# Query and key stacks filled tile to tile on chip, and six expert units moved, in a fused image and text block

## The chip, the cores and the metric

One core of one Trainium2 chip runs the whole program in one launch. The metric is the device time of an execution in microseconds, from three runs of the kernel before. The profile is that of one further execution.

## The reference, cut to what matters

Eight batch items go through the same block. For each item an attention-free mixer makes 256 rows from the image, 128 text rows are looked up, and the 384 rows of 256 features (16 heads of 16) go through self-attention with a relative position term in a band of nine positions, and then through eight experts, all of which are computed and weighted per row.

```python
h = _L0_tok_ref(x, ...)                                  # 8 x 256 x 256
h = concatenate([h, _L0_txt_ref(x_txt, W_E)], axis=1)    # 8 x 384 x 256
h = h + _L0_attn_ref(_layernorm(h), ...)
h = h + _L0_ffn_ref(_layernorm(h), ...)

# in the attention
q = shape((hidden_states @ Wq + bq) * SCALING)
k = shape(hidden_states @ Wk + bk)
attn_weights = einsum('btd,bsd->bts', q, k) + _rel_to_abs(rel_logits)
attn_probs = softmax(attn_weights)

# in the experts
h = silu(einsum('btd,edi->beti', x, Wg)) * einsum('btd,edi->beti', x, Wu)
out = einsum('bte,betd->btd', weights, einsum('beti,eid->betd', h, Wd))
```

## The kernel before

**Rounds.** `schedule` writes one order of steps that all engines follow, each with its own part of a step. Round 0 does the attention of item 0 and prepares the weights; rounds 1 to 7 do the attention of item b and, between its steps, the experts of item b-1 (`rounds`: round 0 is unrolled, 1 to 6 are a loop, 7 is unrolled); a last round has only the experts of item 7. Engines run free of each other but for semaphores, so an engine's order is fixed by the program and its pace by what it waits for.

**Expert units.** The experts of one item are 48 units in a fixed order: `gate` and `up` tiles (12 TensorE instructions in the trace, in line L924) and `down` products (L945, in two parts per expert, 8 and 4 instructions in the trace). After an `up` VectorE makes the product `hT` (L1375), after a `down` it adds the weighted result to `res` (L1387). The tables `FILL_MIX`, `FILL_MAXIMA`, `FILL_NEGATE` and `FILL_OUT` say how many units TensorE takes behind each attention step; they are there to fill the time in which it would wait. The units come in the same order always, so a number that grows in an early step moves every later unit forward.

**A round, stage by stage.** (1) The mixing stage: `mix_in` to `turn_norm`. VectorE computes here both the router of the experts and the norms of the next item; `turn_norm` turns the normed rows on TensorE (L666) and `project_qk` multiplies them by the query and key weights (L750). (2) The stacking stage: query and key, in float32, are each split into three bf16 parts of 128 x 768 (`parts`, 1536 bytes a partition): ScalarE casts the first (L1002), VectorE takes the rest (L1209), casts the second (L1211) and subtracts for the third (L1213). In `project_rel` SyncE writes the six parts to memory (`d_parts`, L568) and reads them back twelve times, six into the query stack `q_st` and six into the key stack `k_st` (L573); in each copy sixteen partitions, eight apart, take 12,288 bytes each. A row of the stack, a partition's slot n, holds part `Q_PART[n]` or `K_PART[n]`; with six slots one bf16 product gives the score to float32 accuracy. Between them SyncE writes the position logits (`d_band_t`, L584) and reads them back as a band (`band_t`, L600). VectorE turns the first two heads of the band (L1228, `band_h`), ScalarE the others (L1023). (3) The maxima stage: 24 steps `maxima(n)`, each two score tiles and their band on TensorE (L790, L798) and a reduction on VectorE (L1233), with nine expert units between. (4) `negate`: the negative maxima go back into two rows of `q_st`. (5) `attend`, 24 steps: scores, band, exponential, values. (6) The out stage: `turn_outputs`, `turn_attn`, `turn_weights`, `rel_values`, with the last expert units of the item, and then `residual` (L895) of the next round, which waits for all of them.

**Queues.** All these transfers are issued by SyncE on one queue, in program order; each is split over the sixteen DMA engines. `store`, `fetch` and the window reads of the out stage are on that queue too. GpSimd's part (roots of the norms, the windows of the band) is not touched.

**Scratch.** `Z` is one array of 8192 words a partition in which every stage has its zones. Before, the six parts lie at 0 to 2304, then `qf`, `kf`, `rel_log`, `rel_log_b`; `band_h` lies at 0 to 3264, over the parts, `qf` and `kf`. Hence the waits in `maxima` at n = 0: ScalarE and VectorE wait for `k_out`, the end of the writes of the parts to memory, and TensorE waits for `stacked`.

Of the kernel before, what the change touches and what calls it, by code (L numbers as in the profile page):

```python
# [81 lines left out]
            ("norm_stats", 2), ("router_pick", 1), ("turn_norm", 2), ("project_qk", 0),  # L82
            ("project_rel", 1), ("project_v", 14)]
# [3 lines left out]
FILL_NEGATE = 3  # L87
FILL_OUT = [("turn_outputs", 3), ("turn_attn", 6), ("turn_weights", 1), ("rel_values", 1)]
# [17 lines left out]
def fusion_block(nc, a, out):  # L106
# [11 lines left out]
    def sig(name, n, unit=1, first=0):  # L118
        return Signal(sem(name), n, unit, first)

    with ctx:
# [63 lines left out]
        def zone(start, *dims, rows=P):  # L185
# [3 lines left out]
            if len(dims) > 1:  # L189
# [9 lines left out]
        qf, kf = zone(2304, KT, T), zone(3072, KT, T)  # L199
        rest = zone(4928, KT, T)  # L200
        rel_log = zone(3840, TT, RJ)
        parts = [Z[:, at:at + KT * T // 2].bitcast(BF16).rearrange("p (m t) -> p m t", m=KT)
                 for at in range(0, 6 * KT * T // 2, KT * T // 2)]
# [18 lines left out]
        rel_log_b = Z[:, 4272:4272 + TT * RJ // 2].bitcast(BF16).rearrange("p (i r) -> p i r", i=TT)  # L222
# [16 lines left out]
        d_parts = nc.dram_tensor("d_parts", [6, P, KT, T], BF16, kind="Internal").ap()  # L239
# [38 lines left out]
        q_out, k_out = sig("q_out", 3, 16), sig("k_out", 3, 16)  # L278
        stacked = sig("stacked", 2 * SLOTS + 1, 16)
# [173 lines left out]
        def _(sp):  # L453
# [108 lines left out]
            def project_rel(b):  # L562
# [15 lines left out]
                part_out(0, proj_act, 3, q_out)  # L578
                part_out(1, split, 2, q_out)
                part_out(2, split, 3, q_out)  # L580
                part_out(3, proj_act, 6, k_out)
# [5 lines left out]
                part_out(4, split, 5, k_out)  # L587
                part_out(5, split, 6, k_out)

                if later(b):  # L590
                    sp.wait_ge(sc_pe.sem, sc_pe.at(b - 1, ITEMS))
                else:
                    sp.wait_ge(pool_consts, 8)
# [961 lines left out]
```

## Time and profile before

| what | value |
|---|---|
| median of three runs | 1241.84 us (1238.32 to 1251.61) |
| profiled execution, span from its first to its last instruction | 1241.0 us |
| TensorE busy (matmul) | 1023.4 us, 82% |
| VectorE busy | 751.7 us, 61% |
| ScalarE busy | 451.2 us, 36% |
| mean granted TensorE clock | 0.949 |
| moved by DMA | 87.87 MB |
| writes of parts to memory (`d_parts`) | 48 transfers of 192 KB |
| reads into `q_st` and `k_st` | 48 and 48 transfers of 192 KB |

Times of the profile count from the first instruction. A round of the loop is 143.4 us long; the one looked at below begins its mixing stage near 600 us and ends at 743.4. A row of a timeline gives the start, the duration, the engine, the line, the operation, its tiles, and in square brackets how long the engine was idle before it and what ended that idle time. SPq rows are transfers as they are issued, not as they land. A row of a window table gives a stretch, the busy time of each engine in it, the granted TensorE clock, the share of the sixteen DMA engines that is busy, and the rate in GB/s.

### The profile page before, as it was taken

Reading aid. Unit: us, or ns where it says so; the run is one execution under the profiler, and the core shown is the slowest. Engines: PE = TensorE matmul, PEld = TensorE weight load, DVE = VectorE, ACT = ScalarE, POOL = GpSimd, SP = SyncE. Lnnn points to the kernel's source line nnn. Section 1 sums busy time; section 2 is a strip of 40 time slices with the busy share of each in tenths; the row PEclk is TensorE's granted clock in tenths of the full one; section 3 lists DMA queues with packets and bytes.
Section 4 is the critical chain, followed back from the end, with each engine's and each line's share of the span. In section 5 each row is a group of like instructions: output and inputs, shape, how many; then the busy total and the mean of one; then the engine's idle time right before and its main releaser. Section 6 shows DMA issues by size and latency. Waiting matters only on the chain.

```text
span 1241.0 us, 16784 instructions
## 1 busy us (share of the span) xinstructions
PE 1023.4 (82%) x5668; PEld 745.0 (60%) x5668; DVE 751.7 (61%) x1605; ACT 451.2 (36%) x651; POOL 242.6 (20%) x262
## 2 busy tenths in 40 slices
PE   5446689879898898878898798888898888987798
PEld 4221378628785477636786287745786277762687
DVE  5466364865568556774648655675658746486443
ACT  1134313472235522453134723355124631247211
POOL 4258120040200311031200402013200312004000
PEclk9677799989999999999999999999999899998899
DMA  5394206302081203602062111802044020620100
GB/s 159 120 232 145 40 5 177 62 10 57 6 211 30 39 18 89 148 10 52 4 180 59 31 34 35 202 10 39 18 146 92 10 52 5 180 60 14 40 1 13
DMA packets 96962, 87.87 MB, mean 71 GB/s; under 512 B 67281, under 2 KB 85074, under 8 KB 95090
## 3 DMA queue, kind: packets, MB, share of 16 engines
q1 hardware_dynamic: 96524, 86.24, 28.2%
q0 software_dynamic: 384, 1.05, 0.3%
q8 instruction: 17, 0.28, 0.1%
q14 instruction: 37, 0.30, 0.1%
HBM read 60.35 MB, written 26.92 MB: 70 GB/s over the span
## 4 chain that ended last, share of the span: by engine, by line
PE 34%; issue 23%; DVE 19%; DMA 9%; SPq 5%; ACT 5%; POOL 4%; POOLq 0%; DVEq 0%; ACTq 0%
PE S L924 10%; DMA k_st<-d_parts 6%; DVE maxima L1233 5%; PE S L945 5%; SPq L573 4%; PE S L855 4%; PE S L838 4%; DVE S L1254 3%; PE S L790 3%; PE S L750 3%; ACT scratch L1045 3%; DVE res L1387 2%; PE S L666 1%; DMA txt_row<-in_L_txt_W_E,txt_idx 1%; DMA w_d<-in_L_ffn_Wg 1%
## 5 line engine op out<-in xcount | busy, mean ns | idle before, releaser
L1506 POOL TENSOR_TENSOR bands<-scratch,one 64x432 f32<-64x432 f32 x128 | 119.2, 931 | 529.0 <-ACT scratch L1045 523.4
L1082 ACT ACTIVATE silu<-S 128x384 f32<-128x384 f32 x128 | 62.9, 491 | 371.4 <-PE S L924 260.2
L1233 DVE TENSOR_REDUCE maxima<-S 128x2 f32<-128x768 f32 x192 | 172.7, 951 | 27.3 <-PE S L798 26.2
L945 PE MATMUL S<-w_d,hT 128*128 128x256 f32 x768 | 182.7, 382 | 1.5 <-DVE hT L1375 0.7
L1254 DVE TENSOR_TENSOR S<-S,bands 64x144 f32<-64x144 f32 x384 | 154.4, 402 | 48.1 <-PE S L838 37.5
L1045 ACT ACTIVATE scratch<-S 128x768 f32<-128x768 f32 x192 | 155.4, 811 | 60.4 <-DVE S L1254 45.1
L790 PE MATMUL S<-k_st,q_st 128*128 128x384 bf16 x384 | 102.7, 334 | 65.3 <-DVE maxima L1233 37.1
L945 PEld LDWEIGHTS S<-w_d,hT 128*128 128x128 f32 x768 | 142.4, 190 | 21.7 <-issue 2.3
L1375 DVE TENSOR_TENSOR hT<-silu,S 128x384 f32<-128x384 f32 x128 | 70.7, 552 | 118.6 <-PE S L924 96.9
L838 PE MATMUL S<-q_st,k_st 128*128 128x384 bf16 x384 | 99.9, 360 | 41.7 <-ACT scratch L1045 37.9
L838 PEld LDWEIGHTS S<-q_st,k_st 128*128 128x128 bf16 x384 | 25.8, 100 | 135.3 <-ACT scratch L1045 99.4
L790 PEld LDWEIGHTS S<-k_st,q_st 128*128 128x128 bf16 x384 | 37.6, 98 | 113.8 <-DVE maxima L1233 55.4
L1387 DVE SCALAR_TENSOR_TENSOR res<-S,wgt,res 128x256 f32<-128x256 f32 x168 | 75.4, 479 | 39.3 <-PE S L945 39.1
L1023 ACT ACTIVATE scratch<-scratch 128x816 bf16<-128x816 bf16 x56 | 92.6, 1699 | 15.4 <-DMA scratch<-d_band_t 15.4
L855 PE MATMUL S<-scratch,v_one 128*17 128x384 f32 x768 | 86.2, 534 | 12.4 <-ACT scratch L1045 12.3
L924 PE MATMUL S<-x_hi,wu_hi 128*128 128x384 f32 x256 | 72.3, 364 | 23.5 <-DVE hT L1375 23.5
L798 PE MATMUL S<-scratch,ident_b 128*128 128x132 bf16 (+1 forms) x384 | 85.8, 224 | 0.0
L924 PE MATMUL S<-x_hi,wg_hi 128*128 128x384 f32 x256 | 78.4, 387 | 0.0
L666 PE MATMUL S<-ident,scratch 128*128 128x128 f32 (+1 forms) x196 | 30.2, 294 | 45.3 <-DVE scratch L1127 28.4
L924 PE MATMUL S<-x_hi,wg_lo 128*128 128x384 f32 x256 | 66.7, 342 | 0.0
L924 PE MATMUL S<-x_lo,wg_hi 128*128 128x384 f32 x256 | 66.7, 342 | 0.0
L924 PE MATMUL S<-x_lo,wu_hi 128*128 128x384 f32 x256 | 66.6, 342 | 0.0
(167 smaller groups left out, 1510.7 us busy)
## 6 DMA issues: line engine op xcount, KB each, us to landing
bands<-d_band_s SPq DMA_DIRECT2D x16, 864.0 KB, 8.8
scratch<-d_band_t SPq DMA_DIRECT2D x8, 1632.0 KB, 8.2
d_parts<-scratch SPq DMA_DIRECT2D x48, 192.0 KB, 1.9
q_st<-d_parts SPq DMA_DIRECT2D x48, 192.0 KB
k_st<-d_parts SPq DMA_DIRECT2D x48, 192.0 KB
d_band_w<-bands SPq DMA_DIRECT2D x32, 240.0 KB, 3.8
out<-scratch SPq DMA_DIRECT2D x8, 384.0 KB, 2.6
x_in<-in_x SPq DMA_DIRECT2D x8, 256.0 KB, 3.3
```

The costliest lines, as they stand in the source:

```text
L790: pe.matmul(S[:, bank, PAD:PAD + T], q_st[:, h, i * P:(i + 1) * P], k_st[:, h, :], start=True, stop=False, skip_group_check=True)
L798: mm = pe.matmul(S[rows, bank, at + w0:at + w1], ident_b[rows, rows], band_h[rows, i, h, w0:w1], start=False, stop=True, skip_group_check= ...
L838: mm = pe.matmul(S[:, 2 * (n % 3) + l, PAD:PAD + T], k_st[:, h, i * P:(i + 1) * P], q_st[:, h, :], start=True, stop=True)
L855: mm = pe.matmul(S[32 * l:32 * l + VC, 6 + g % 2, 0:T], v_one[:, i, h, :], p_t[:, h % PTS, i, :], start=(i == VALUE_TILES[0]), stop=(i == ...
L924: mm = pe.matmul(dst[:, 0:T], ws[:, e, k, m * P:(m + 1) * P], xs[:, k, :], start=(j == 0), stop=(j == 3 * KT - 1))
L945: mm = pe.matmul(D[:, i // 2, (i % 2) * E:(i % 2 + 1) * E], hT[:, (FT * e + m) % 3, i * P:(i + 1) * P], w_d[:, e, m, :], start=(m == 0), s ...
L1023: nc.scalar.activation(band_h[:, :, heads], band_t[:, :, :, heads].rearrange("p i w h -> p i h w"), ACT.Copy).then_inc(band_turned.sem, 1)
L1045: nc.scalar.activation(dst, S[:, c0:c0 + 2, PAD:PAD + T], ACT.Exp).then_inc(exp_done.sem, 1)
L1233: dve.tensor_reduce(dst, S[:, c0:c0 + 2, PAD:PAD + T], AX, ALU.max).then_inc(max_done.sem, 1)
L1254: dve.tensor_tensor(win, win, band, ALU.add).then_inc(sc_add.sem, 1)
L1387: dve.scalar_tensor_tensor((out_st if last else res)[:, i], D[:, i // 2, (i % 2) * E:(i % 2 + 1) * E], wgt[:, i, e:e + 1], res[:, i], ALU. ...
L1506: nc.gpsimd.tensor_tensor(bands[rows, :, :, 2 * pair:2 * pair + 2].rearrange("p i w h -> p h i w"), win, one[rows].unsqueeze(2).unsqueeze( ...
```

## The change

Three things change. The six parts no longer go through memory: each of the twelve copies into a stack reads a part tile on chip (128 partitions of 1536 bytes) and writes sixteen partitions of the stack, and it is issued as soon as its part has been cast, all slots of one part together. The query copies come first, then the position logits, then the key copies, then the read of the band; the wait for the end of the last round's scores is moved ahead of them. The parts of the key and the position logits get other zones in `Z`, so that `band_h` lies over the query parts, `qf` and `kf` only; ScalarE and VectorE wait for the query copies (and ScalarE for the last split) in place of `k_out`. And five numbers of the fill tables change, which moves six units out of the fill behind `project_v`: two go to `router_pick`, one to `turn_norm`, one to `negate`, two to `rel_values`.

```diff
 FILL_MIX = [("residual", 0), ("mix_in", 0), ("turn_x2", 0), ("mix_sums", 0), ("router", 1),
             ("mix_out", 0), ("router_zone", 1), ("mix_norm", 1), ("router_rank", 2),
-            ("norm_stats", 2), ("router_pick", 1), ("turn_norm", 2), ("project_qk", 0),
-            ("project_rel", 1), ("project_v", 14)]
+            ("norm_stats", 2), ("router_pick", 3), ("turn_norm", 3), ("project_qk", 0),
+            ("project_rel", 1), ("project_v", 8)]
...
-FILL_NEGATE = 3
-FILL_OUT = [("turn_outputs", 3), ("turn_attn", 6), ("turn_weights", 1), ("rel_values", 1)]
+FILL_NEGATE = 4
+FILL_OUT = [("turn_outputs", 3), ("turn_attn", 6), ("turn_weights", 1), ("rel_values", 3)]
...
-        qf, kf = zone(2304, KT, T), zone(3072, KT, T)
+        qf, kf = zone(1152, KT, T), zone(1920, KT, T)
...
-                 for at in range(0, 6 * KT * T // 2, KT * T // 2)]
+                 for base in (0, 3264) for at in range(base, base + 3 * KT * T // 2, KT * T // 2)]
...
-                def part_out(n, done, k, out):
+                def stack(st, base, order, part, done, k, into):
+
                     sp.wait_ge(done.sem, done.at(b, k))
-                    sp.dma_start(d_parts[n], parts[n]
-                                 ).then_inc(out.sem, 16)
-
-                def stack(st, base, order):
                     for n in range(SLOTS):
-                        sp.dma_start(
-                            st[NEG + n:P:G8].rearrange("p h t -> p (h t)"),
-                            d_parts[base + order[n]].rearrange("(d g) m t -> d (g m t)", d=AD)
-                        ).then_inc(stacked.sem, 16)
...
+                        if order[n] == part:
+                            sp.dma_start(
+                                st[NEG + n:P:G8].rearrange("p h t -> p (h t)"),
+                                parts[base + part].rearrange("p m t -> p (m t)")
+                            ).then_inc(into.sem, 16)
...
+                stack(q_st, 0, Q_PART, 0, proj_act, 3, q_stacked)
+                stack(q_st, 0, Q_PART, 1, split, 2, q_stacked)
+                stack(q_st, 0, Q_PART, 2, split, 3, q_stacked)
...
+                stack(k_st, 3, K_PART, 0, proj_act, 6, k_stacked)
+                stack(k_st, 3, K_PART, 1, split, 5, k_stacked)
+                stack(k_st, 3, K_PART, 2, split, 6, k_stacked)
...
-                    pe.wait_ge(stacked.sem, stacked.at(b, 2 * SLOTS + 1))
+                    pe.wait_ge(q_stacked.sem, q_stacked.at(b, SLOTS + 1))
+                    pe.wait_ge(k_stacked.sem, k_stacked.at(b, SLOTS))
...
-                    act.wait_ge(k_out.sem, k_out.at(b, 3))
+                    act.wait_ge(q_stacked.sem, q_stacked.at(b, SLOTS + 1))
+                    act.wait_ge(split.sem, split.at(b, 6))
...
-                    dve.wait_ge(k_out.sem, k_out.at(b, 3))
+                    dve.wait_ge(q_stacked.sem, q_stacked.at(b, SLOTS + 1))
```

What stands on SyncE's queue in the stacking stage of round 7 (the lines of the changed kernel are some nine lower): before,

```order
L568 DMA d_parts<-scratch 128x768 x4
L584 DMA d_band_t<-scratch 128x3x144
L568 DMA d_parts<-scratch 128x768 x2
L594 DMA q_st<-d_zero 2x6144
L573 DMA q_st<-d_parts 16x6144 x6
L600 DMA scratch<-d_band_t 128x3x2176
L573 DMA k_st<-d_parts 16x6144 x6
```

and now:

```order
L578 DMA q_st<-d_zero 2x6144
L569 DMA q_st<-scratch 16x8x768 x6
L585 DMA d_band_t<-scratch 128x3x144
L569 DMA k_st<-scratch 16x8x768 x6
L594 DMA scratch<-d_band_t 128x3x2176
```

Six transfers are gone, the copies into the stacks come from `scratch`, and the read of the band, which stood between the two stacks, is the last of the stage.

On TensorE, round 7, from the last `down` of the mixing stage to the query projection (L945 and L937 are `down`, L666 and L657 turn the normed rows, L924 and L916 are `gate`, the rows with wg, and `up`, those with wu): before,

```order
L945 MATMUL S<-w_d,hT 128x256 x6
L666 MATMUL S<-ident,scratch 128x128 x6
L924 MATMUL S<-x_hi,wg_hi 128x384 x2
L924 MATMUL S<-x_lo,wg_hi 128x384 x2
L924 MATMUL S<-x_hi,wg_lo 128x384 x2
L924 MATMUL S<-x_hi,wu_hi 128x384 x2
L924 MATMUL S<-x_lo,wu_hi 128x384 x2
L924 MATMUL S<-x_hi,wu_lo 128x384 x2
L750 MATMUL S<-scratch,w_q 128x384 x4
```

and now, from the `up` that has come to stand ahead of the turn (its `gate` and the same last `down` stand before it):

```order
L916 MATMUL S<-x_hi,wu_hi 128x384 x2
L916 MATMUL S<-x_lo,wu_hi 128x384 x2
L916 MATMUL S<-x_hi,wu_lo 128x384 x2
L657 MATMUL S<-ident,scratch 128x128 x6
L916 MATMUL S<-x_hi,wg_hi 128x384 x2
L916 MATMUL S<-x_lo,wg_hi 128x384 x2
L916 MATMUL S<-x_hi,wg_lo 128x384 x2
L916 MATMUL S<-x_hi,wu_hi 128x384 x2
L916 MATMUL S<-x_lo,wu_hi 128x384 x2
L916 MATMUL S<-x_hi,wu_lo 128x384 x2
L937 MATMUL S<-w_d,hT 128x256 x4
L741 MATMUL S<-scratch,w_q 128x384 x4
```

A `gate` and an `up` stand ahead of the turn that were not there, and one `down` part (8 instructions in the trace) behind the next pair, ahead of the query projection.

On TensorE, round 7, from the turn of the relative weights (L666, L657, into 72 rows) to `residual` (L895, L887): before,

```order
L666 MATMUL S<-ident,scratch 72x128 x6
L945 MATMUL S<-w_d,hT 128x256 x4
L885 MATMUL S<-scratch,rel_v 128x384 x2
L945 MATMUL S<-w_d,hT 128x256 x2
L895 MATMUL S<-w_o,scratch 128x256 x6
```

and now:

```order
L657 MATMUL S<-ident,scratch 72x128 x6
L916 MATMUL S<-x_hi,wg_hi 128x384 x2
L916 MATMUL S<-x_lo,wg_hi 128x384 x2
L916 MATMUL S<-x_hi,wg_lo 128x384 x2
L877 MATMUL S<-scratch,rel_v 128x384 x2
L916 MATMUL S<-x_hi,wu_hi 128x384 x2
L916 MATMUL S<-x_lo,wu_hi 128x384 x2
L916 MATMUL S<-x_hi,wu_lo 128x384 x2
L937 MATMUL S<-w_d,hT 128x256 x6
L887 MATMUL S<-w_o,scratch 128x256 x6
```

The last `gate` and `up` of the item's experts, which stood ahead of the turn, now stand behind it, and both parts of the last `down` behind the relative values. Ahead of this, the out stage begins with an `up` and a first `down` part (8 instructions in the trace) that were done before `attend`.

## Rows read from the trace of the kernel before

**Rows 1.** The page's first line, and the chain of waits in order of time.

```profile
span 1241.0 us, 16784 instructions
...
65.07 12.20 DMA w_d<-in_L_ffn_Wg
...
639.69 9.95 DMA k_st<-d_parts
```

**Rows 2.** Timeline of TensorE, mixing stage to the first maximum, one loop round.

```profile
614.28 2.75 PE L945 MATMUL S<-w_d,hT 128*128 128x256 f32 x12
619.09 0.88 PE L666 MATMUL S<-ident,scratch 128*128 128x128 f32 x6 [2.06 <-DVE scratch L1127]
619.72 0.60 PE L924 MATMUL S<-x_hi,wg_hi 128*128 128x384 f32 x2
...
621.92 2.74 PE L750 MATMUL S<-scratch,w_q 128*128 128x384 f32 x8
...
649.95 0.33 PE L790 MATMUL S<-k_st,q_st 128*128 128x384 bf16 x1 [1.19 <-DMA k_st<-d_parts]
```

**Rows 3.** Timeline of SyncE's issues in the same round.

```profile
626.18 3.37 SPq L568 DMA_DIRECT2D d_parts<-scratch  x4
...
632.28 3.68 SPq L573 DMA_DIRECT2D q_st<-d_parts  x6
...
636.63 3.65 SPq L573 DMA_DIRECT2D k_st<-d_parts  x6
```

**Rows 4.** Windows of the stacking stage: engines' busy time, granted clock, DMA share, GB/s.

```profile
634.00:636.00 2.00, 2.00 (x11) 1.77 (x10) 0.88 (x3) 0.00 (x0) 0.00 (x0) 1.00 1.11 270
636.00:638.00 2.00, 2.00 (x13) 2.00 (x13) 0.52 (x2) 0.49 (x1) 0.00 (x0) 1.00 0.97 197
...
640.00:642.00 2.00, 2.00 (x11) 1.78 (x10) 0.56 (x2) 0.00 (x0) 0.00 (x0) 1.00 1.02 411
...
646.00:648.00 2.00, 2.00 (x12) 1.87 (x12) 0.88 (x2) 1.99 (x2) 0.00 (x0) 1.00 1.00 203
```

**Rows 5.** Timeline of VectorE around the norm, the band's first heads and the first maxima.

```profile
617.19 0.87 DVE L1387 SCALAR_TENSOR_TENSOR res<-S,wgt,res 128x256 f32<-128x256 f32 x2
617.99 1.05 DVE L1127 TENSOR_SCALAR scratch<-hid,mv,rstd 128x256 f32<-128x256 f32 x3
...
647.60 1.68 DVE L1228 COPY scratch<-scratch 128x408 bf16<-128x408 bf16 x2
650.60 1.82 DVE L1233 TENSOR_REDUCE maxima<-S 128x2 f32<-128x768 f32 x2 [1.32 <-PE S L798]
```

**Rows 6.** Timeline: an up tile waiting for its bank, and a later triple of maxima.

```profile
609.27 0.62 PE L924 MATMUL S<-x_hi,wu_hi 128*128 128x384 f32 x2 [1.55 <-DVE hT L1375]
...
657.60 2.69 DVE L1233 TENSOR_REDUCE maxima<-S 128x2 f32<-128x768 f32 x3 [0.54 <-PE S L798]
```

**Rows 7.** Timeline of TensorE in the out stage, and the first step behind it.

```profile
725.56 1.03 PE L945 MATMUL S<-w_d,hT 128*128 128x256 f32 x4
...
727.62 2.86 PE L895 MATMUL S<-w_o,scratch 128*128 128x256 f32 x12 [1.03 <-DVE scratch L1387]
```

**Rows 8.** Timeline of round 0, SyncE's issues and TensorE's first maximum.

```profile
51.16 3.31 SPq L568 DMA_DIRECT2D d_parts<-scratch  x4
...
57.02 3.68 SPq L573 DMA_DIRECT2D q_st<-d_parts  x6
...
74.48 0.48 PE L790 MATMUL S<-k_st,q_st 128*128 128x384 bf16 x1 [18.27 <-DMA k_st<-d_parts]
```

**Rows 9.** Windows around two idle times of TensorE, columns as in rows 4.

```profile
1082.30:1084.80 2.50, 0.00 (x0) 0.00 (x0) 0.51 (x1) 0.51 (x1) 0.00 (x0) 1.00 0.62 62
1085.00:1095.00 10.00, 8.55 (x58) 6.20 (x56) 8.95 (x12) 3.72 (x3) 0.00 (x0) 1.00 0.72 144
...
1166.10:1170.30 4.20, 0.00 (x0) 0.00 (x0) 2.86 (x11) 0.00 (x0) 1.05 (x2) 0.76 0.02 5
1170.40:1181.80 11.40, 10.18 (x39) 9.81 (x40) 2.83 (x10) 4.65 (x8) 0.00 (x0) 0.50 0.00 0
```

More of the change, by code:

```diff
@@ L220, in fusion_block @@
         emb_v_rows, half_head = zone(7656, AD, rows=HJ), zone(7672, HH, rows=HJ)
-        rel_log_b = Z[:, 4272:4272 + TT * RJ // 2].bitcast(BF16).rearrange("p (i r) -> p i r", i=TT)
+        rel_log_b = Z[:, 2688:2688 + TT * RJ // 2].bitcast(BF16).rearrange("p (i r) -> p i r", i=TT)
         BAND_AT = ZF - TT * ROWB // 2
@@ L236, in fusion_block @@
         REL_BANKS = (O, S[:, 2])
-        d_parts = nc.dram_tensor("d_parts", [6, P, KT, T], BF16, kind="Internal").ap()
         d_zero = nc.dram_tensor("d_zero", [2, AH, T], BF16, kind="Internal").ap()
@@ L277, in fusion_block @@
         split = sig("split", 6)
-        q_out, k_out = sig("q_out", 3, 16), sig("k_out", 3, 16)
-        stacked = sig("stacked", 2 * SLOTS + 1, 16)
+        q_stacked, k_stacked = sig("q_stacked", SLOTS + 1, 16), sig("k_stacked", SLOTS, 16)
         rel_t_out, rel_s_out = sig("rel_t_out", P // BT, 16), sig("rel_s_out", TT, 16)
@@ L564, in project_rel @@
                     sp.wait_ge(zeroed, N_ZERO * 16)
-                def part_out(n, done, k, out):
+                def stack(st, base, order, part, done, k, into):
                     sp.wait_ge(done.sem, done.at(b, k))
-                    sp.dma_start(d_parts[n], parts[n]
-                                 ).then_inc(out.sem, 16)
-                def stack(st, base, order):
                     for n in range(SLOTS):
-                        sp.dma_start(
-                            st[NEG + n:P:G8].rearrange("p h t -> p (h t)"),
-                            d_parts[base + order[n]].rearrange("(d g) m t -> d (g m t)", d=AD)
-                        ).then_inc(stacked.sem, 16)
[L578 to L581, printed above, removed]
+                        if order[n] == part:
[3 more added lines that the diff above has]
+                            ).then_inc(into.sem, 16)
+                if later(b):
+                    sp.wait_ge(sc_pe.sem, sc_pe.at(b - 1, ITEMS))
+                else:
+                    sp.wait_ge(pool_consts, 8)
+                sp.dma_start(q_st[0:NEG], d_zero).then_inc(q_stacked.sem, 16)
+                stack(q_st, 0, Q_PART, 0, proj_act, 3, q_stacked)
+                stack(q_st, 0, Q_PART, 1, split, 2, q_stacked)
+                stack(q_st, 0, Q_PART, 2, split, 3, q_stacked)
                 sp.wait_ge(proj_act.sem, proj_act.at(b, 10))
@@ L586, in project_rel @@
                         rel_log_b[c * BT:(c + 1) * BT]).then_inc(rel_t_out.sem, 16)
[L587 to L593, printed above, removed]
-                sp.dma_start(q_st[0:NEG], d_zero).then_inc(stacked.sem, 16)
-                sp.wait_ge(q_out.sem, q_out.at(b, 3))
-                stack(q_st, 0, Q_PART)
+                stack(k_st, 3, K_PART, 0, proj_act, 6, k_stacked)
+                stack(k_st, 3, K_PART, 1, split, 5, k_stacked)
+                stack(k_st, 3, K_PART, 2, split, 6, k_stacked)
                 sp.wait_ge(proj_pe.sem, proj_pe.at(b, 10))
@@ L602, in project_rel @@
                              ).then_inc(band_t_in.sem, 16)
-                sp.wait_ge(k_out.sem, k_out.at(b, 3))
-                stack(k_st, 3, K_PART)
                 if not later(b):
```

2 lines of the change are left out of this document (1 added, 1 removed).

## The prediction

> **What bounds the kernel now.** I read the page first, then the chain of waits, then one loop round as a timeline by engine. The profiled execution spans 1241.0 us [rows 1]; the median of the three runs is 0.8 us longer, so sums are made on the span and 0.8 is added. In every round the chain of waits runs through the copies into the key stack for some ten us, 9.95 in the round I follow [rows 1]. It looks as if the stacks were the bound, but TensorE hardly stands still there: behind the value projection it does fourteen expert units, and waits only 1.19 us for the key stack before the first maximum at 649.95 [rows 2]. So the chain is a tie between a DMA path and TensorE's fill, and a faster DMA path is worth only what the fill can be moved for. From SyncE's issues the reader sees the path: parts out from 626.18, query stack from 632.28, key stack from 636.63 [rows 3], first maximum 649.95. The window table says what that path is made of: while the copies run, the DMA engines are busy throughout at 197 to 203 GB/s, with 270 at the start, and the read of the band runs at 411 [rows 4].
>
> **The change part by part.** Times are those of the followed round.
>
> *Mixing stage.* TensorE ends its `down` at 617.03 and waits 2.06 us for the normed rows [rows 2]. Now a gate and an up stand there, 2.2 us together (619.72 to 621.92, rows 2), so they end at 619.2. VectorE has one more accumulate ahead of the norms, half of 0.87 us [rows 5], so the turn comes 0.5 us later, at 619.6. Behind the turn a first `down` part is added: twelve instructions take 2.75 us [rows 2], eight 1.8. The query projection moves from 621.92 to 624.2: +2.3, and with it everything up to the parts.
>
> *Fill of the stacking stage.* Before, between the query projection and 648.76 (649.95 less 1.19), stand ten gates and ups (1.1 each, 11.0), two full downs (5.5) and a first part (1.8): 18.3 us. Now there are six gates and ups, a full down and a second part (0.9): 10.3. TensorE is through at 648.8 + 2.3 - 8.0 = 643.1.
>
> *The copies.* The first trigger, the cast of the first query part, stood at 626.18 [rows 3] and moves to 628.5. From there the DMA engines have twelve copies (2.36 MB), the position logits (0.11 MB, about 0.5 us at the copies' rates) and the band (1.67 MB, 4.1 us at 411 GB/s, rows 4). Before, the same without the logits took from 632.28 to 649.95, 17.7 us: 11.8 for the copies at 200 GB/s, 4.1 for the band, and 1.8 for start and landing. What the trace does not show is a copy from chip to chip. Nearest rows: 197 to 203 GB/s, and 270 where the first copies run (rows 4); the other ends are 411 GB/s, the band's rate, and, if each row of 1536 bytes costs more than a read of 12,288 did, half of 200. I take 225, near the copies' own rows and a little above, because part order alternates the slots: 10.5 us. Everything has landed at 628.5 + 1.8 + 0.5 + 10.5 + 4.1 = 645.4. SyncE issues a copy in 0.6 us (3.68 for six, rows 3), so issuing does not hold it back, and what is queued behind the waits on SyncE (the read of the band, the writes of the band's other form) is needed later only.
>
> What is late next is the band: it stood between the stacks, in the cover of the key copies, and is now last. VectorE turns the first two heads in 1.68 us [rows 5] after it lands, which nothing hides now. TensorE starts its first maximum at 645.4 + 0.9 = 646.3, after 3.2 us without work, and VectorE its first reduction at 647.1 instead of 650.60 [rows 5]: -3.5. With 200 GB/s it is -2.2, with 270 -5.3.
>
> By the Trainium skill, "SBUF — State Buffer", section "Door 1: The DMA port swizzle", a transfer is as fast as the ports that its partitions reach; by its formula sixteen partitions eight apart reach eight of sixteen, an estimate of 218 GB/s at its 27.2 a port. By that rule the source on chip wins nothing, and the stage's gain is -3.2; the trace agrees, with 197 to 203 against 411. Without it the copies could run like the band, which is the first rival.
>
> *Maxima and negate.* Nine units as before, but one second `down` part less and a gate more. A triple of maxima takes VectorE 2.69 us and a wait of 0.54 for TensorE [rows 6], in which a unit's VectorE step fits. The fourth unit of `negate` is a second part; its four units are as long as the three before. I take +0.2, bounds -0.7 and +0.8.
>
> *Out stage.* An up and a first `down` part come here from before `attend`: 1.1 + 1.8 = 2.9 us, in a stage in which TensorE is busy until the last down, then waits 1.03 us for VectorE [rows 7]. Nothing covers them. And the last up now stands right ahead of the last down, which needs its product; such a wait lasted 1.55 us elsewhere [rows 6], bounds 0 and 1.6; I take 0.5 as VectorE is free. Sum +3.4.
>
> *The new waits of ScalarE and VectorE* for the query copies cost nothing: these land before the band, for which both wait already. The moved wait for the last round's scores has long been met.
>
> *Round 0* has no expert units, and its whole path is exposed: from the query copies' issue at 57.02 to the first maximum at 74.48 [rows 8]. Now it begins at 51.16, with the same 1.8 + 0.5 + 10.5 + 4.1 + 0.9: first maximum at 69.0, -5.5; at 200 GB/s -4.2. The loading of expert weights, issued behind and on the chain at 65.07 [rows 1], moves ahead by as much. I take -5.
>
> *Sum.* Per expert round -3.5 + 0.2 + 3.4 = +0.1, and seven of these +0.7 (with the mixing stage in the first term). 1241.0 - 5 + 0.7 = 1236.7, plus 0.8: 1238 us. What the path gains goes back in the out stage: no change that can be told, as about 1% can with this kernel.
>
> **The rivals.**
>
> *Copies that run like the band.* If copies on chip use all the DMA path's rate, they are held by issuing, 0.6 us each: 7.1 us, 3.4 less. The stage is then bound by TensorE at 643.1 and 1.7 us of band turning: first reduction at 643.8, -6.8. That is 3.3 us more in each of eight rounds: 1238 - 26 = 1212. For it: nothing is read from memory any more, and the first copies of before ran at 270 [rows 4]. Against it: the steady 197 to 203 [rows 4], with the same sixteen partitions written.
>
> *Copies that are slower, and the kernel with them.* One copy is now 128 rows of 1536 bytes, read and written in the same memory. From about 1.9 us more per round than in my sum, that is below 190 GB/s, it decides: 8 x 1.9 = 15 us, beyond 1253. At 165 GB/s it is 3.8 us a round, 1268; at half of 200, 13 us a round, about 1340. For it: 190 is close under the rows that I have. Against it: the same rows of 1536 bytes went out to memory before, six parts (1.18 MB) between 626.18 and 632.28 [rows 3], at 193 GB/s at least.
>
> *The clock.* TensorE would stand for 3.2 us behind the fill. A gap of 2.5 us left the clock at 1.00, one of 4.2 us was followed by 11.4 us at 0.50, that is 1.2 of 2.4 GHz [rows 9]. In the maxima stage TensorE works 8.55 of 10 us (1085 to 1095) [rows 9], which is 17.1 at half clock: 11.4 us at that clock lose 4.7, a third of them 1.6. In seven rounds that is 11 to 33 us, 1249 to 1271. Against it: VectorE's share of that stage is 8.95 of 10, so that TensorE's loss is partly hidden. The Trainium skill, "TensorE: Matmul & The Clock Gate", section "Part 1: The HAM clock gate", has the clock follow how busy the engine was of late; the trace agrees with its 4.2 us, and by that rule this rival's time stands, by the 2.5 us alone it would not.
>
> *The change doesn't do what it says*, so that the stacks still come over memory: 1241 plus the moved units, 1260. The order of SyncE's queue speaks against it.
>
> **How the numbers follow.** Forecast 0.42 (its own range 1229 to 1251), fast copies 0.33, slower copies 0.13, the clock 0.10, the last 0.02. Faster by over 1%, below 1229: the fast copies and 0.02 of the forecast, 0.35. Slower, beyond 1254: 0.12 of the slow copies, 0.06 of the clock, the last, and 0.02 of the forecast, 0.22. The rest is the same: 0.43. The range goes from 1206, a little below the fast copies, to 1262, which leaves out the worse half of the slow copies and a tail at either end.
>
> **What would show it.** In the trace after: copies into the stacks at 200 to 270 GB/s in a window of the stage, and no `d_parts`; the read of the band landing last; TensorE idle for 2 to 4 us ahead of the first maximum (ended by VectorE's L1228 or the band) where it was 1.19; the 2.06 before the turn nearly gone; the out stage 3 us longer; round 0's first maximum near 69. It is wrong if the copies run near 400 GB/s, if TensorE has no gap before the maxima, if the clock falls there round by round, or if the out stage does not grow.

## The result and the profile after

The changed kernel takes 1271.43 us (median of four runs, 1270.3 to 1282.71), the kernel before beside it 1242.88 us: a ratio of 1.023 with a 95% interval of 1.017 to 1.030. It is slower, by 1.7 to 3.0%, and it lies above the predicted range. The profiled execution spans 1268.4 us, 27.4 us more than before [rows 1].

The page's first line, the line on the DMA packets, and the round's copies in the chain of waits (start, us, what):

```profile
span 1268.4 us, 16760 instructions
...
DMA packets 100801, 78.42 MB, mean 62 GB/s; under 512 B 66513, under 2 KB 90450, under 8 KB 100466
...
647.36 8.78 DMA scratch<-d_band_t
656.25 0.89 DVE scratch L1221
657.19 0.39 PE S L782
```

The chain no longer runs through a copy into the key stack. It runs through the read of the band and the turn of the first two heads, as the prediction said it would.

To compare all rounds I took from each trace of TensorE the starts and ends of its groups of matmuls, and made six stages of a loop round: query projection to first maximum; first to last maxima matmul; from there to the first score (the "entry" to the attention loop); first score to last value; last value to the residual; residual to the next query projection (with the mixing). Means of the rounds 1 to 6, in us:

```
kernel              to 1st max  maxima  entry  scores  out    mixing  round
before                 28.05    26.19    5.52   27.81  18.54   38.18  144.29
after                  22.58    27.32    8.67   26.90  22.72   41.01  149.19
```

The stage that the change is about became 5.5 us shorter. The other stages together became 10.4 us longer, which more than eats that: entry (+3.15), out (+4.18), mixing (+2.8) and maxima (+1.1), less 0.9 that the scores gave back.

The stacking stage in the timelines of SyncE, VectorE and TensorE, and in windows (us, busy time of PE, PEld, DVE, ACT, POOL, granted clock, DMA share, GB/s); they answer to [rows 2 to 5]:

```profile
634.62 2.74 PE L741 MATMUL S<-scratch,w_q 128*128 128x384 f32 x8
...
657.19 0.39 PE L782 MATMUL S<-k_st,q_st 128*128 128x384 bf16 x1 [3.41 <-DVE scratch L1221]
```

```profile
638.88 3.83 SPq L569 DMA_DIRECT2D q_st<-scratch  x6
...
643.46 3.77 SPq L569 DMA_DIRECT2D k_st<-scratch  x6
647.36 0.52 SPq L594 DMA_DIRECT2D scratch<-d_band_t  x1
```

```profile
640.00:643.00 3.00, 3.00 (x21) 2.79 (x20) 2.81 (x4) 2.50 (x6) 0.00 (x0) 1.00 0.99 241
643.00:646.00 3.00, 3.00 (x17) 2.79 (x16) 2.96 (x8) 0.04 (x1) 0.00 (x0) 1.00 1.14 200
646.00:649.00 3.00, 3.00 (x19) 3.00 (x18) 0.82 (x2) 0.94 (x2) 0.00 (x0) 1.00 1.08 241
649.00:651.00 2.00, 2.00 (x11) 1.77 (x10) 0.71 (x2) 0.00 (x0) 0.00 (x0) 1.00 1.15 236
...
653.00:655.50 2.50, 0.78 (x5) 0.46 (x3) 0.00 (x0) 0.25 (x1) 0.00 (x0) 1.00 1.02 379
```

```profile
656.25 1.68 DVE L1221 COPY scratch<-scratch 128x408 bf16<-128x408 bf16 x2 [4.06 <-DMA scratch<-d_band_t]
658.17 1.86 DVE L1226 TENSOR_REDUCE maxima<-S 128x2 f32<-128x768 f32 x2 [0.24 <-PE S L790]
```

The reader sees both stacks' copies go out back to back and run at 200 to 241 GB/s, the band last, and TensorE 3.41 us without work. In round 0 the first maximum stands at 70.05 instead of 74.48 [rows 8].

Now the place that the prediction priced at +0.2 us together with the maxima. The entry to the attention loop, on TensorE and on ScalarE:

```profile
684.78 1.94 PE L937 MATMUL S<-w_d,hT 128*128 128x256 f32 x8
687.69 0.49 PE L657 MATMUL S<-ident,maxima 128*8 128x128 f32 x3 [0.97 <-DVE res L1380]
689.41 1.13 PE L937 MATMUL S<-w_d,hT 128*128 128x256 f32 x4 [1.23 <-DVE neg_max L1231]
690.19 0.70 PE L916 MATMUL S<-x_hi,wg_hi 128*128 128x384 f32 x2
...
693.53 1.15 PE L830 MATMUL S<-q_st,k_st 128*128 128x384 bf16 x6
696.39 0.50 PE L830 MATMUL S<-q_st,k_st 128*128 128x384 bf16 x2 [1.71 <-ACT scratch L1038]
```

```profile
693.72 0.49 ACT L1075 ACTIVATE silu<-S 128x384 f32<-128x384 f32 x1 [1.61 <-PE S L916]
694.23 1.28 ACT L1038 ACT_TABLE_LOAD   x1
```

Behind the last maxima stands a first `down` part. The turning of the second half of the maxima (L657) waits for its two accumulates, 0.97 us; and since the second `down` part follows at once, that waits for the negated maxima, 1.23 us. Both waits guard accumulation bank 5, into which the maxima are turned and the second `down` parts write. The first of them reaches further than the bank: a first part writes to bank 4, but the code counts the accumulates of all parts seen so far (`acc_of(seen["down"])`), so the turning waits for those of the first part too. Before, an up stood behind the last maxima, and the turning waited only for the reduction:

```profile
677.49 0.49 PE L666 MATMUL S<-ident,maxima 128*8 128x128 f32 x3 [0.19 <-DVE maxima L1233]
```

The same order of units stands below, in the three-back kernel.

The out stage, and the granted clock in three stretches of the same round and in one of the round after it:

```profile
729.41 0.62 PE L916 MATMUL S<-x_hi,wg_hi 128*128 128x384 f32 x2 [0.32 <-ACT silu L1075]
...
734.78 0.85 PE L657 MATMUL S<-ident,scratch 128*72 128x128 f32 x6 [0.40 <-DVE scratch L1267]
...
739.80 2.85 PE L937 MATMUL S<-w_d,hT 128*128 128x256 f32 x12 [0.78 <-DVE hT L1368]
743.25 2.86 PE L887 MATMUL S<-w_o,scratch 128*128 128x256 f32 x12 [0.59 <-DVE scratch L1380]
```

```profile
594.00:609.60 15.60, 15.50 (x82) 12.92 (x82) 10.35 (x23) 2.44 (x6) 2.90 (x5) 1.00 0.11 37
609.60:619.80 10.20, 10.20 (x36) 9.40 (x34) 3.54 (x16) 2.11 (x4) 1.66 (x3) 0.50 0.00 0
...
657.00:660.40 3.40, 3.21 (x13) 2.45 (x14) 3.16 (x5) 0.99 (x1) 0.00 (x0) 0.55 0.17 21
...
760.00:770.00 10.00, 8.45 (x43) 8.05 (x42) 4.86 (x16) 2.60 (x5) 3.37 (x5) 1.00 0.00 0
```

Right behind the 3.41 us without work TensorE runs 3.4 us at 1.2 GHz, and in the mixing stage of this round 10.2 us; in the next mixing stage (760 to 770) it does not.

### The profile page after: what moved, and what is told of

The parts are those of the page before. It is cut to its first block, busy times and chain, and to the rows that moved or that the text cites. A ratio compares the mean times of both kernels' runs of the same rounds, so it can differ in the third digit from the quotient of the medians.

```text
span 1268.4 us, 16760 instructions
## 1 busy us (share of the span) xinstructions
PE 1043.3 (82%) x5668; PEld 755.2 (60%) x5668; DVE 749.0 (59%) x1605; ACT 449.2 (35%) x651; POOL 242.4 (19%) x262
## 4 chain that ended last, share of the span: by engine, by line
PE 38%; issue 24%; DVE 15%; DMA 8%; ACT 7%; POOL 4%; SPq 2%; POOLq 0%; DVEq 0%; ACTq 0%
PE S L916 11%; PE S L937 8%; DMA scratch<-d_band_t 5%; DVE maxima L1226 4%; PE S L847 4%; PE S L830 4%; PE S L782 3%; ACT scratch L1038 3%; PE S L741 3%; DVE S L1247 2%; SPq L569 2%; PE S L657 1%; DMA txt_row<-in_L_txt_W_E,txt_idx 1%; DVE res L1380 1%; DMA w_d<-in_L_ffn_Wu 1%
## 5 line engine op out<-in xcount | busy, mean ns | idle before, releaser
L937 PE MATMUL S<-w_d,hT 128*128 128x256 f32 x768 | 182.2, 382 | 14.6 <-DVE neg_max L1231 8.5
L782 PE MATMUL S<-k_st,q_st 128*128 128x384 bf16 x384 | 106.4, 342 | 73.2 <-DVE scratch L1221 38.2
L937 PEld LDWEIGHTS S<-w_d,hT 128*128 128x128 f32 x768 | 141.7, 190 | 36.0 <-DVE neg_max L1231 10.6
L1380 DVE SCALAR_TENSOR_TENSOR res<-S,wgt,res 128x256 f32<-128x256 f32 x168 | 74.9, 479 | 41.5 <-PE S L937 41.2
L916 PE MATMUL S<-x_hi,wu_hi 128*128 128x384 f32 x256 | 74.4, 372 | 17.0 <-DVE hT L1368 16.8
L916 PE MATMUL S<-x_hi,wg_hi 128*128 128x384 f32 x256 | 81.3, 400 | 2.3 <-ACT silu L1075 2.3
L1406 POOL TENSOR_TENSOR rstd<-mv,eps 128x3 f32<-128x3 f32 (+1 forms) x24 | 4.6, 194 | 339.1 <-DVE mv L1114 339.1
L916 PE MATMUL S<-x_lo,wg_hi 128*128 128x384 f32 x256 | 69.2, 353 | 0.0
L916 PE MATMUL S<-x_hi,wg_lo 128*128 128x384 f32 x256 | 67.4, 345 | 0.0
L916 PE MATMUL S<-x_lo,wu_hi 128*128 128x384 f32 x256 | 67.3, 345 | 0.0
```

Of the source, the lines that this page charges most:

```text
L782: pe.matmul(S[:, bank, PAD:PAD + T], q_st[:, h, i * P:(i + 1) * P], k_st[:, h, :], start=True, stop=False, skip_group_check=True)
L916: mm = pe.matmul(dst[:, 0:T], ws[:, e, k, m * P:(m + 1) * P], xs[:, k, :], start=(j == 0), stop=(j == 3 * KT - 1))
L937: mm = pe.matmul(D[:, i // 2, (i % 2) * E:(i % 2 + 1) * E], hT[:, (FT * e + m) % 3, i * P:(i + 1) * P], w_d[:, e, m, :], start=(m == 0), s ...
L1380: dve.scalar_tensor_tensor((out_st if last else res)[:, i], D[:, i // 2, (i % 2) * E:(i % 2 + 1) * E], wgt[:, i, e:e + 1], res[:, i], ALU. ...
```

## The experiments

Two theories stood at the start. **A**: the moved units cost the time, because other kinds of units now stand at the entry to the attention loop and in the out stage. **B**: the copies on chip cost it. A third, **C**, puts it on the clock, behind the new gap. The edits are numbers of the fill tables unless something else is shown.

**Copies or units.** The copies with the numbers of before, and the numbers of the change with the copies of before:

```diff
 after.py
-("router_pick", 3), ("turn_norm", 3), ("project_v", 8), FILL_NEGATE = 4, ("rel_values", 3)
+("router_pick", 1), ("turn_norm", 2), ("project_v", 14), FILL_NEGATE = 3, ("rel_values", 1)
```

> The changed copies with the fill numbers of the kernel before (1, 2, 14; 3; 1). Theory A (the moved units cost the time, above all the kinds of units that now stand at the entry to the attention loop): the copies alone cost nothing; TensorE's fourteen units are the bound again, its wait of 1.19 us for the key stack goes, the entry (last maxima matmul to first score) is 5.5 us and the way from the last value matmul to the residual 18.5 us, as before; 7 x 1.2 and some 3 us of round 0 are gained: 1229 to 1236 us. Theory B (the copies on chip themselves cost time, as contention for the memory or as a lower clock): the loss stays with the copies, over 1255 us.

1224.92 us, ratio 0.987 (0.984 to 0.989). Entry 5.51, out 18.55, first maximum after 26.79 us: theory A. B falls. The time is 4 us below the expected range, and the scores took 26.8 us instead of 27.8: four of their seven stages have no half-clock stretch.

```diff
 before.py
-("router_pick", 1), ("turn_norm", 2), ("project_v", 14), FILL_NEGATE = 3, ("rel_values", 1)
+("router_pick", 3), ("turn_norm", 3), ("project_v", 8), FILL_NEGATE = 4, ("rel_values", 3)
```

> The copies of the kernel before with the fill numbers of the change (3, 3, 8; 4; 3). Theory A: the first maximum comes 27.9 us after the query projection as before, held by the copies, with a gap of 8 to 9 us on TensorE ahead of it; entry 8.7 us, last value to residual 22.7 us, mixing stage 3 us longer: 11 us a round more than before, 1310 to 1330 us, and up to 1345 if the clock falls behind the long gap. Theory B: the moved units as such cost little, under 1265 us.

1317.12 us, ratio 1.060 (1.057 to 1.063). Entry 8.67 and out 22.71 are those of the changed kernel within 0.01 us, so neither has to do with the copies. TensorE's first maximum in this kernel:

```profile
676.74 0.51 PE L924 MATMUL S<-x_hi,wu_lo 128*128 128x384 f32 x2
686.11 0.50 PE L790 MATMUL S<-k_st,q_st 128*128 128x384 bf16 x1 [8.87 <-DMA k_st<-d_parts]
```

Over memory the stacks hold the first maximum at 28.1 us behind the projection however early TensorE is done; on chip they hold it at 22.6. That is what the copies are worth with these fill numbers: 5.5 us a round, some 46 us of the kernel (1317.12 to 1271.43). With the numbers of before, where TensorE's units hold the first maximum, they are worth 17 (1242.24 for the kernel before, run beside these two, to 1224.92). The moves alone cost 75 (1242.24 to 1317.12).

**Three units back.** The next three units, a gate, an up and a first part, nearly fit into the gap of 3.41 us. With them in it, the order of units at the entry is again that of before:

```diff
 after.py
-("project_v", 8), FILL_NEGATE = 4, ("rel_values", 3)
+("project_v", 11), FILL_NEGATE = 3, ("rel_values", 1)
```

> The change with three of its six units back in the stacking stage (project_v 11, negate 3, rel_values 1; router_pick and turn_norm stay at 3): 34 units stand ahead of the second negation again, as before, so that a gate, an up and a first down part fill it. Theory A: the three units fit into the gap of 3.4 us ahead of the first maximum, so query projection to first maximum stays at 22.6 to 23 us, the entry falls from 8.7 to 5.5, last value to residual from 22.7 to 18.5, the maxima stage to 26.2: rounds of about 141.5 us, 1224 to 1232 us, faster than both kernels. Clock theory (C: the half clock behind the new gap and in the mixing stage costs most): entry and out stage keep 8 and 21 us and more, only the 1.1 us of the maxima stage and the mixing stage come back: 1255 to 1262 us.

1210.48 us, ratio 0.974 (0.971 to 0.977), faster than both and by more than expected. The four stages that A gave a time came out as it said (22.84, 26.18, 5.52, 18.55). The expected round of 141.5 us left 68.4 for the scores and the mixing stage; they took 67.1, the mixing stage 39.81 at full clock in the rounds 1 to 6 instead of the 41.01 of the changed kernel. And rounds of 140.2 us are worth more against a mean of 144.3 before than against the 143.3 of a round without longer half-clock stretches, from which I had worked. Its entry, on TensorE:

```profile
658.45 0.60 PE L916 MATMUL S<-x_hi,wu_hi 128*128 128x384 f32 x2
...
659.93 0.49 PE L657 MATMUL S<-ident,maxima 128*8 128x128 f32 x3 [0.19 <-DVE maxima L1226]
660.18 0.60 PE L916 MATMUL S<-x_hi,wg_hi 128*128 128x384 f32 x2
...
662.38 1.89 PE L937 MATMUL S<-w_d,hT 128*128 128x256 f32 x8
664.10 0.81 PE L830 MATMUL S<-q_st,k_st 128*128 128x384 bf16 x4
```

An up stands behind the last maxima, the turning waits 0.19 us for the reduction itself, and a gate follows it without a wait.

**The mixing units back, the entry as changed.**

```diff
 after.py
-("router_pick", 3), ("turn_norm", 3), ("project_v", 8)
+("router_pick", 1), ("turn_norm", 2), ("project_v", 11)
```

> The change with the three units of the mixing stage back in the stacking stage (router_pick 1, turn_norm 2, project_v 11; negate 4 and rel_values 3 as changed): still 31 units ahead of the second negation. Theory A: the gap ahead of the first maximum is filled (first maximum 22.6 to 23 us behind the query projection), the mixing stage is 3 us shorter, the maxima stage 26.2 us, but the entry stays at 8.7 and the last value to residual at 22.7: 4 us a round less than the change, 1240 to 1246 us. Theory C: with the gap gone the half clock goes, and the entry and the out stage shorten too: under 1232 us.

1274.55 us, ratio 1.027 (1.024 to 1.030): above what either theory allowed, A by 28.6 us. The gap was filled (22.84 us in most rounds, maxima 26.64), but the entry became 10.1 to 10.3 us instead of 8.67 in all rounds but the first, and the mixing stage stayed at 40.8 in most, instead of 37.7. Its windows of one round:

```profile
609.00:619.20 10.20, 10.18 (x35) 9.52 (x36) 3.47 (x17) 2.11 (x4) 1.28 (x3) 0.52 0.00 0
630.00:633.40 3.40, 3.40 (x13) 3.40 (x13) 0.00 (x0) 1.47 (x3) 1.40 (x1) 0.52 0.00 0
688.00:691.40 3.40, 3.40 (x10) 3.04 (x11) 0.48 (x1) 0.00 (x0) 0.00 (x0) 0.51 0.10 18
```

The clock fell right behind the two waits at the entry (688 to 691.4) and again in the mixing stage. So a fall of the clock does not need the gap ahead of the maxima. Nor do the two waits bring it by themselves: the changed kernel has the same two, and its entry ran at full clock in all of the rounds 1 to 7 (granted clock 1.00). What it hung on was asked again below.

**Which units at the entry.** Four kernels move the boundary. The order of the units repeats every six (gate, up, first part, second part, gate, up), so the number ahead of the second negation sets what stands there:

```diff
 after.py: project_v, FILL_NEGATE, rel_values
+ 8, 3, 4    f1: first part last, then second part, gate, up
+ 9, 4, 2    f2: second part last, then gate, up, gate, up
+ 10, 3, 2   f3: gate last, then up, gate, up
+ 5, 3, 7    f4: up last, then gate, up, first part (as before, an expert earlier)
```

> The change with one unit, the last gate of the second negation, moved on to the out stage (negate 3, rel_values 4): at the entry a first down part follows the last maxima, then a second part, a gate and an up. Theory A1 (the two down parts around the negation cost most, by the accumulates ahead of the turned maxima and by the wait for the negated ones): the entry falls by the gate alone, from 8.7 to 7.6 us, the first wait of TensorE in the attention loop (1.71 us) goes down by no more than 0.5, the out stage grows by 1.1: the same time as the change within 5 us, 1266 to 1276. Theory A2 (the gate costs most, as the load of ScalarE's exp table has to wait for its silu): entry and first scores together lose 2 us or more besides the gate itself: under 1262 us.

1270.25 us, ratio 1.026 (1.022 to 1.029). The same time as the change. Entry 7.61 in the rounds at full clock (9.1 where a half-clock stretch lies in it), first wait in the scores 1.41 instead of 1.71: the two `down` parts are the cost. Beside its own length the gate, whose silu stands ahead of ScalarE's table load, is worth 0.3 us.

> The change with one of the three units of the out stage in the stacking stage (project_v 9, rel_values 2; negate 4): everything shifts by one, so that a second down part with one accumulate follows the last maxima, and the negation holds a gate, an up, a gate and an up, with no down part that has to wait for it. Theory A1: 4 units as in the change, but the wait of 1.23 us is gone and that of 0.97 halved: entry 6.2 to 6.6 us, out stage 20.4: a round of 143 to 144.5 us, 1230 to 1241 us. Theory A2 and any theory by the number of units: entry 8 us and more, 1250 us and more.

1243.51 us, ratio 1.003 (1.001 to 1.004), 28 us better than the change with one unit moved, and 2.5 us above the expectation. No unit waits for the negation; entry 6.90, a little more than expected, as the turning still waits 1.37 us for the second part's accumulate. The maxima stage took 27.3 us at full clock and 28.5 to 28.9 in the five rounds of seven with a half-clock stretch.

> The change with two units back in the stacking stage (project_v 10, negate 3, rel_values 2): a gate follows the last maxima, the negation holds an up, a gate and an up, no down part is near. Theory A1: entry 4.6 to 5.2 us, TensorE's gap ahead of the first maximum 1 to 1.5 us, out stage 20.4 us: a round of about 141.5 us, 1214 to 1226 us. By the clock (theory C) a gap of 1.4 us would still bring half clock into the maxima stage: 27 us there instead of 26.2 to 26.5.

1229.24 us, ratio 0.991 (0.988 to 0.994), 3 us above the expectation. Entry 5.06 as expected. The maxima stage took 27.66 us, but not by the clock:

```profile
641.60:669.20 27.60, 22.44 (x148) 15.68 (x149) 24.69 (x33) 11.62 (x10) 0.00 (x0) 1.00 0.31 65
```

```profile
632.40:658.60 26.20, 21.71 (x147) 15.17 (x147) 24.59 (x33) 12.07 (x11) 0.00 (x0) 1.00 0.33 69
```

The first window is this kernel's maxima stage, the second that of the three-back kernel. VectorE has about the same work (24.7 and 24.6 us) and TensorE's clock is full in both. What differs is which nine units stand there (TensorE is busy 22.4 instead of 21.7 us) and which triples of maxima they meet, and that is worth 1.4 us.

> The change with six units fewer ahead of the second negation than in the kernel before (project_v 5, negate 3, rel_values 7), that is one whole expert, so that the same kinds of units stand there as before, while the out stage gets six units more and TensorE's gap ahead of the first maximum grows to some 6 us. Theory A (kinds): entry 5.5 us; out stage 18.5 + 7.6 = 26 us; maxima stage 26.2 at full clock and up to 28.5 if the clock falls behind the long gap (theory C); a round of 148 to 150.5 us, 1264 to 1284 us. A theory by the number of moved units: entry 7 us and more.

1271.47 us, ratio 1.024 (1.021 to 1.028). Six units moved to the out stage, and the entry is 5.52 to the hundredth as before: kinds count, not numbers. The out stage took 25.57, seven more. The gap ahead of the first maximum was 6.36 us, and behind it:

```profile
657.90:662.00 4.10, 4.10 (x15) 2.59 (x16) 3.29 (x5) 0.74 (x1) 0.00 (x0) 0.50 0.28 51
```

The maxima stage took 28.09 instead of 26.19 with the same units in it, so here the clock is worth 1.9 us a round.

**The bank itself.** All numbers as changed, but the second half of the maxima is turned in bank 0, which is free by then:

```diff
 after.py
-            owed[:] = [("negated", 1)]
+            owed[:] = []
...
-                if seen["down"]:
+                if seen["down"] and not half:
                     pe.wait_ge(acc_done.sem, acc_done.at(b - 1, acc_of(seen["down"])))
...
-                    last = turn(S[0:AH // 2, 5, i * P:(i + 1) * P],
+                    last = turn(S[0:AH // 2, 0 if half else 5, i * P:(i + 1) * P],
```

(ScalarE's and VectorE's reads follow to that bank, and the first score waits for them.)

> The change with all its numbers, but the second half of the maxima is turned and negated in accumulation bank 0 (free by then) instead of bank 5, which the second down parts also write; the turning then waits for no accumulate, and no down part waits for the negated maxima. Theory A1 (the shared bank makes the units' kinds matter): the waits of 0.97 and 1.23 us go, the entry falls from 8.7 to 6.2 to 6.6 us, maxima and out stage stay: 15 us less than the change, 1250 to 1261 us. Rival (VectorE's time behind the last maxima is what costs, whatever the bank): the entry stays above 8 us, 1265 us and more.

1253.75 us, ratio 1.009 (1.006 to 1.012), 17.7 us less than the change. The entry is 6.04:

```profile
681.14 1.94 PE L937 MATMUL S<-w_d,hT 128*128 128x256 f32 x8
682.92 0.49 PE L657 MATMUL S<-ident,maxima 128*8 128x128 f32 x3
683.25 1.03 PE L937 MATMUL S<-w_d,hT 128*128 128x256 f32 x4
...
687.29 1.15 PE L830 MATMUL S<-q_st,k_st 128*128 128x384 bf16 x6
```

The same units in the same order, and no wait is left between them. The two waits that guard the shared bank are what made their kinds matter. How much of the first would go with a count that leaves the first part out, in bank 5 as before, no run shows.

The maxima stage did not stay as expected: in the profiled execution it took 28.37 us instead of 27.32, with half clock in it in each of the rounds 1 to 7, where the changed kernel has it in five of them, and for 5.3 to 6.1 us in four. One of these:

```profile
652.60:657.90 5.30, 5.28 (x20) 3.89 (x21) 3.47 (x5) 2.13 (x3) 0.00 (x0) 0.50 0.44 99
```

**One more unit out of the mixing stage, and the clock.**

```diff
 after.py
-("turn_norm", 3), ("project_v", 8), FILL_NEGATE = 4, ("rel_values", 3)
+("turn_norm", 2), ("project_v", 12), FILL_NEGATE = 3, ("rel_values", 1)
```

> The three-back kernel (project_v 11, negate 3, rel_values 1) with the first down part behind the turn of the norms moved into the stacking stage too (turn_norm 2, project_v 12). Theory A (TensorE is the bound from the mixing stage to the first maximum, the copies only tie with it): the query projection comes 1.8 us earlier, the first maximum at the same time, 1207 to 1214 us. If the copies are the bound there: up to 1.8 us a round less, 1197 to 1203 us.

1209.08 us, ratio 0.974 (0.971 to 0.977), the same as the three-back kernel: mixing 38.09, first maximum after 24.57. TensorE is the bound there and the copies have 2.0 us to spare (24.57 less the 22.58 to which they hold the changed kernel).

The kernel with the mixing units back (above), with bank 0:

> The kernel with the three mixing units back in the stacking stage (router_pick 1, turn_norm 2, project_v 11; negate 4, rel_values 3) and bank 0 for the second negation. By the plain sum: query projection to first maximum 22.9, maxima 26.6, entry 6.4, last score to last value 26.9, out stage 22.7, mixing 37.7 at full clock: 143.2 us a round, 1232 us. If the half clock that made this mixing stage 40.8 us follows from the waits at the entry, it goes with them: 1228 to 1238 us. If it has another cause (the longer out stage), the mixing stage keeps 40 us and more: 1245 to 1260 us.

1232.44 us, ratio 0.993 (0.991 to 0.995), as the plain sum said: entry 6.04, mixing 37.7 in nearly all rounds, at full clock:

```profile
592.00:602.00 10.00, 9.90 (x54) 9.29 (x53) 5.00 (x16) 2.39 (x5) 0.74 (x2) 1.00 0.00 1
602.00:612.00 10.00, 6.48 (x32) 5.31 (x30) 8.91 (x29) 0.99 (x2) 4.46 (x7) 1.00 0.00 0
```

Taking the two waits out of the entry took 42 us off the kernel (1274.55 to 1232.44): 28 of them at the entry itself, over seven rounds, and 14 in the mixing stages, which begin some 55 us later and kept their clock. That the falls there depend on what happens elsewhere in the round is shown by this pair; by what way is not, and the same edit on the changed kernel left three of its four long falls. In the rounds 1 to 6 the kernels with neither gap nor waits (copies alone, three back, turn_norm two, and this one) have no fall of 10 us in a mixing stage; the moves alone have two, bank 0 alone, with its gap of 3.4 us, three, f1 and the gate-last kernel one each, but f2 has none, nor has f4, though its gap is nearly twice that of the change. So the gap alone doesn't decide it. Where such a fall comes, it begins 16.0 to 16.4 us behind the residual in all of these kernels, so within one kernel the same work runs at half clock in one round and at full clock in another.

## Why the prediction was wrong

Its terms, against the two traces (seven loop rounds, us):

```
                                             predicted   measured
projection to first maximum, 7 x -5.8           -40.6      -39.5
mixing stage, 7 x 2.3                           +16.1      +18.3
maxima and entry, 7 x 0.2                        +1.4      +30.2
scores and values                                 0         -7.0
out stage, 7 x 3.4                              +23.8      +29.2
round 0 ahead of its mixing stage                -5         -3.9
sum                                              -4.3      +27.4
```

**The copies** came out as worked out. 225 GB/s was taken, and the windows show 200 to 241; "the band is late next", the uncovered turn of 1.68 us and a gap of 3.2 us (3.41 measured) were right. The first rival, copies like the band, did not come: only the band itself runs faster (379 in the last window). By the Trainium skill, "SBUF — State Buffer", section "Door 1: The DMA port swizzle", the estimate was 218 GB/s; the trace agrees, with windows of 200 to 241 on either side of it. The second rival, slower copies, did not come either.

**The failed step is the term for maxima and negate, "I take +0.2, bounds -0.7 and +0.8".** It was 4.3 us a round. I counted how many units the stages hold and how long each is, and read their kinds wrongly. With 31 units ahead of the second negation instead of 34, the nine units of the maxima stage hold one second part less and one first part more, not a gate more, and that first part is the last of them. The second part that I took for the fourth unit of the negation is its first. So the change moves three units from ahead of the second negation to behind it, and as the unit sequence is fixed, a first and a second `down` part came to stand on either side of it. The code that the prediction had before it says what this means: `negate` waits on TensorE for the accumulates seen so far, and a second part waits for what it is owed. I had priced a wait of this kind for the last up, and none here. Of the 3.15 us at the entry, 2.0 are the two waits less the 0.19 that was there before; with what hangs on them the bank experiment gave 2.6 back, and the 0.5 left is longer units. In the maxima stage, 0.45 us come from which units meet which triples (26.64 in the rounds at full clock), the rest from the clock.

**The clock** was given a chance of 0.10 and 11 to 33 us, all of it in the maxima stage. It did fall there, on top of the main cause, but cost less: in the changed kernel five of seven maxima stages, with 3.4 us at half clock, took 27.6 us against 26.6, which is 4.9 us. Against it I had held that VectorE's share partly hides TensorE's loss. By the prediction's working 3.4 us at half clock lose TensorE 1.4 us, and the stage lost 1.0. Long stretches in the mixing stage the prediction did not have at all: four mixing stages took 41.5 us against 39.9 without, 6.4 us. But the kernel before had shorter ones in two of its own (39.1 us against 37.7, 2.9 us), and the mixing term as a whole is off by 2.2 only. Net of these the clock makes some 8 of the 31.7 us that separate forecast and result. The Trainium skill, "TensorE: Matmul & The Clock Gate", section "Part 1: The HAM clock gate", has the clock follow how busy the engine was of late; behind the 3.41 us gap the trace agrees (0.55), as it did behind the 4.2 us of [rows 9], while ahead of the long fall TensorE was busy 15.50 of 15.60 us by the rows. Why the clock fell there stays open.

**The out stage**: 2.9 us of units and a wait of 0.5 were predicted; +4.18 was measured. The wait for hT is 0.78, as foreseen at the last up and down; but with two small ones that I had not worked out (0.32, 0.40) and 0.59 where 1.03 was [rows 7], the waits there are 2.09 instead of 1.03. The mechanism was right and the size 0.8 short. **The mixing stage**'s +2.3 is +2.1 in the rounds at full clock (39.8 in the three-back kernel, 37.7 before). **Round 0** gained 3.9 instead of 5. **The scores** became faster by 1.0 a round, which was not foreseen: before, four of the seven stages held a half-clock stretch of 3.4 us (27.4 to 27.5 us) and three one of 6.8 (28.3 to 28.7), while after, each holds one of 3.4 (26.7 to 27.2). That is part of the gain; the half microsecond between stages with one stretch of 3.4 on either side stays open.

The claim that what the path gains goes back in the out stage was half of the truth. The change did move too much work out of the stage that it had shortened: its gap of 3.4 us could take three units (first maximum after 22.84 us instead of 22.58), and with them there the same copies make the kernel 2.6% faster than before.

## What to carry to other kernels

Where fill work is a fixed sequence, a count in a table is also a phase: a number changed at one place changes which kind of work stands at each later barrier. So write down, for each barrier, the unit before it and the unit behind it, before and after, and which semaphores and banks each shares with the barrier. And when a path is shortened, look at how much time it leaves uncovered before moving the cover elsewhere: the gap of 3.4 us was in the sum, and the three units that nearly fit it were not tried in thought.

## What was not expected of the hardware

Waits of one microsecond can go with a loss far away: in one pair of kernels, with the two of them at the entry gone, 10.2 us at 1.2 GHz vanished from the mixing stage behind it (0.52 to 1.00 in the windows above). In the other pair, the change and the change with bank 0, there are still three such stretches instead of four, so this is not a rule. What 3.4 us at half clock cost depends on the stage: 1.0 us in the maxima stage, where VectorE is busy 24.6 of 26.2 us, and 1.6 us at the entry, where TensorE alone is busy (10.28 against 8.67). By what rule the fall comes in some mixing stages and not in others of the same kernel stays open.
